# A gated graph network: later steps aggregate h - x through joined weights, on top of the first step's input gates kept in DRAM

### What is the reference?

```python
def step(h, _):
    messages = h[col] @ W_msg.T + b_msg
    agg = jax.ops.segment_sum(messages, row, num_segments=num_nodes)
    gi = agg @ W_ih.T + b_ih
    gh = h @ W_hh.T + b_hh
    i_r, i_z, i_n = jnp.split(gi, 3, axis=-1)
    h_r, h_z, h_n = jnp.split(gh, 3, axis=-1)
    r = jax.nn.sigmoid(i_r + h_r)
    z = jax.nn.sigmoid(i_z + h_z)
    n = jnp.tanh(i_n + r * h_n)
    h_new = (1.0 - z) * n + z * h
    return (h_new, None)
h, _ = jax.lax.scan(step, x, None, length=5)
return layernorm(x + h)
```

### What was edited?

In step 0 (`first_gates`) the products of W_ih with the first aggregate are made alone, ScalarE copies them from PSUM to SBUF (`keep_gi`) and they are stored to DRAM; W_hh h is then added in PSUM. For each leg of the later steps they are loaded back, and ScalarE writes them into the three PSUM banks (`set_seeds`), on which the gate products accumulate. The messages of the later steps are h - x: TensorE only transposes a tile of h (its last tile is multiplied by the identity), VectorE subtracts x instead of adding a bias, and the parts are scaled as they are made. W_ih W_msg is made once by one more product and one more copy. The ScalarE pieces that are expanded within step 0 come one leg earlier.

```diff
@@ -79,7 +79,7 @@
 GATES_AT_LAST = 3
 BY_ACT = (2, 5, 8, 11)
 
-RING_IN_FIRST = {1: (2,), 2: (5,), 3: (8,)}
+RING_IN_FIRST = {0: (2,), 1: (5,), 2: (8,)}
 
 
 def gnn_kernel(nc, x, src, dst, w_msg, b_msg, w_ih, w_hh, b_ih, b_hh, out):
@@ -192,6 +192,8 @@
         diff = pre_n
         gate_z = [work("gate_z0"), work("gate_z1")]
         agg = [work("agg0"), work("agg1")]
+
+        seeds = later.next("seeds", [P, 2, 3, LONG], F32)
         apart = Row(max(later.offset, counting.offset))
         AT_FIRST = apart.offset
         first = apart.next("first", [P, NP], F32)
@@ -243,13 +245,14 @@
         arena = sb("arena", [P, (end[0] + ARENA - nc.sbuf_base + LINE) // 4], F32)
         hT = sb("hT", [P, NP], F32)
         ident = sb("ident", [P, P], F32)
-        wT = sb("wT", [P, 7, P], F32)
+        wT = sb("wT", [P, 10, P], F32)
         bmsg = sb("bmsg", [P, H], F32)
         small = sb("small", [P, 44], F32)
 
         b_two = sb("b_two", [P, H], F16)
         b_rest = sb("b_rest", [P, H], F32)
         ones_two = sb("ones_two", [P, P], F16)
+        zeros_two = sb("zeros_two", [P, P], F16)
         assert arena is not None
         PS = ctx.enter_context(nc.psum_tensor("PS", [P, BANKS, BANK], F32))
 
...
@@ -500,6 +512,20 @@
                     for side in range(1 if q in STORED_TOO else 2):
                         to, data = placing(p, side)
                         sp.dma_start(to, data).then_inc(stored[k % len(stored)], 16)
+                for b in range(LEGS):
+                    for g in range(3):
+                        sp.wait_ge(gi_kept, 3 * b + g + 1)
+                        sp.dma_start(gi_first[:, g, leg_at(0, b):leg_at(0, b) + cols(0, b)],
+                                     seeds[:, b % 2, g, 0:cols(0, b)]).then_inc(gi_stored[b % 2][g], 16)
+                for g in range(3):
+                    sp.wait_ge(gi_stored[0][g], 16 * (LEGS - LEGS // 2))
+                    sp.wait_ge(gi_stored[1][g], 16 * (LEGS // 2))
+                for t in range(1, STEPS):
+                    for b in range(LEGS):
+                        done = t * LEGS + b
+                        if done >= LEGS + 2:
+                            sp.wait_ge(seeds_set, done - LEGS - 1)
+                        sp.dma_start(seeds[:, done % 2, :, 0:cols(t, b)], span_of_all(gi_first, t, b)).then_inc(seeds_in[done % 2], 16)
             with sp.Else():
                 sp.dma_start(g_dst[0:DR, :], dst_2d).then_inc(gs_src_in, 16)
                 sp.dma_start(g_src[0:DR, :], src_2d).then_inc(gs_src_in, 16)
...
@@ -610,8 +637,13 @@
                 for k in range(2 * u, 2 * u + width(u)):
                     for side in range(2 if k == KT - 1 else 1):
                         n = rows(k)
-                        mm = pe.matmul(PS[side * n:(side + 1) * n, msg_bank(t, u), k % 2 * H:(k % 2 + 1) * H],
-                                       hT[:, k * P:k * P + n], wT[:, 6, :], start=t > 0, stop=True, skip_group_check=t == 0)
+                        to = PS[side * n:(side + 1) * n, msg_bank(t, u), k % 2 * H:(k % 2 + 1) * H]
+                        if t == 0:
+                            mm = pe.matmul(to, hT[:, k * P:k * P + n], wT[:, 6, :], start=False, stop=True, skip_group_check=True)
+                        elif k == KT - 1:
+                            mm = pe.matmul(to, hT[:, k * P:k * P + n], ident[:, :], start=True, stop=True)
+                        else:
+                            mm = pe.transpose(to, hT[:, k * P:k * P + n], ident[:, :])
                 mm.then_inc(msg_made, 1)
 
             def turn_nodes(i):
@@ -632,6 +664,11 @@
                 for n, g in enumerate(W_PARTS[i]):
                     mm = pe.transpose(PS[:, W_BANK, n * P:(n + 1) * P], w_raw[:, g, :], ident[:, :])
                 mm.then_inc(w_turned, 1)
+
+            def join_weights():
+
+                pe.wait_ge(w_kept, len(W_PARTS))
+                pe.matmul(PS[:, W_BANK, 0:3 * P], w_raw[:, 6, :], wT[:, 0:3, :], start=True, stop=True).then_inc(w_turned, 1)
 
             def turn_back(g):
                 if g >= 2:
...
@@ -760,36 +799,62 @@
                     wide(KT - 1, j).then_inc(first_made, 1)
                 last_leg(KT - 1).then_inc(first_made, 1)
 
-                def gates(t, b, units=()):
+                RZ = ((0, R_BANK), (1, Z_BANK))
+
+                def first_gates(b, units):
+
+                    hb = span(hT[:, :], 0, b)
+                    gb = span(first[:, :], 0, b)
+                    w = cols(0, b)
+                    if b == 0:
+                        pe.matmul(PS[:, HN_BANK, 0:w], wT[:, 5, :], hb, start=True, stop=True)
+                        pe.wait_ge(kept_by_act, 2)
+                        pe.wait_ge(kept_by_dve, 1)
+                    elif b == 1:
+                        pe.wait_ge(kept_by_act, 4)
+                        pe.wait_ge(kept_by_dve, 3)
+                    if b:
+                        pe.wait_ge(rz_ready, b)
+                    if b == LEGS - 1:
+                        pe.wait_ge(pre_ready, b)
+                        for bank in (R_BANK, Z_BANK, IN_BANK):
+                            pe.matmul(PS[:, bank, 0:LONG], zeros_two[0:2, :],
+                                      ones_two[0:2, 0:LONG // 4].unsqueeze(1).to_broadcast([2, 4, LONG // 4]),
+                                      start=True, stop=True)
+                    for g, bank in RZ:
+                        pe.matmul(PS[:, bank, 0:w], wT[:, g, :], gb, start=b < LEGS - 1, stop=True,
+                                  skip_group_check=True).then_inc(gi_made, 1)
+                    for u in units:
+                        message(1, u)
+                    for g, bank in RZ:
+                        pe.wait_ge(gi_kept, 3 * b + 1 + g)
+                        mm = pe.matmul(PS[:, bank, 0:w], wT[:, 3 + g, :], hb, start=False, stop=True, skip_group_check=True)
+                    mm.then_inc(rz_made, 1)
+                    if b:
+                        pe.wait_ge(pre_ready, b)
+                        pe.matmul(PS[:, HN_BANK, 0:w], wT[:, 5, :], hb, start=True, stop=True)
+                    pe.matmul(PS[:, IN_BANK, 0:w], wT[:, 2, :], gb, start=b < LEGS - 1, stop=True,
+                              skip_group_check=True).then_inc(n_made, 1)
+
+                def gates(t, b):
+
                     done = t * LEGS + b
                     hb = span(hT[:, :], t, b)
                     w = cols(t, b)
-                    gb = agg[b % 2][:, 0:w] if t else span(first[:, :], t, b)
-
-                    if done == 0:
-                        pe.wait_ge(kept_by_act, 2)
-                        pe.wait_ge(kept_by_dve, 1)
-                    elif done == 1:
-                        pe.wait_ge(kept_by_act, 4)
-                        pe.wait_ge(kept_by_dve, 3)
-                    if done:
-                        pe.wait_ge(rz_ready, done)
-                    for g, bank in enumerate((R_BANK, Z_BANK)):
-                        pe.matmul(PS[:, bank, 0:w], wT[:, 3 + g, :], hb, start=True, stop=False)
-                    if t:
-                        pe.wait_ge(agg_kept, done - LEGS + 1)
-                    for g, bank in enumerate((R_BANK, Z_BANK)):
-                        mm = pe.matmul(PS[:, bank, 0:w], wT[:, g, :], gb, start=False, stop=True)
+                    gb = agg[b % 2][:, 0:w]
+                    pe.wait_ge(seeds_set, done - LEGS + 1)
+                    for g, bank in RZ:
+                        pe.matmul(PS[:, bank, 0:w], wT[:, 3 + g, :], hb, start=False, stop=True, skip_group_check=True)
+                    pe.wait_ge(agg_kept, done - LEGS + 1)
+                    for g, bank in RZ:
+                        mm = pe.matmul(PS[:, bank, 0:w], wT[:, THROUGH + g, :], gb, start=False, stop=True, skip_group_check=True)
                     mm.then_inc(rz_made, 1)
-                    for u in units:
-                        message(t + 1, u)
-                    if done:
-                        pe.wait_ge(pre_ready, done)
                     pe.matmul(PS[:, HN_BANK, 0:w], wT[:, 5, :], hb, start=True, stop=True)
-                    pe.matmul(PS[:, IN_BANK, 0:w], wT[:, 2, :], gb, start=True, stop=True).then_inc(n_made, 1)
+                    pe.matmul(PS[:, IN_BANK, 0:w], wT[:, THROUGH + 2, :], gb, start=False, stop=True,
+                              skip_group_check=True).then_inc(n_made, 1)
 
                 for b in range(LEGS):
-                    gates(0, b, IN_FIRST.get(b, ()))
+                    first_gates(b, IN_FIRST.get(b, ()))
 
                 def product(t, b, e):
 
...
@@ -917,6 +982,11 @@
                 nc.scalar.activation(wT[:, g:g + n, :], PS[:, W_BANK, 0:n * P].rearrange("p (g h) -> p g h", g=n),
                                      ACT.Copy).then_inc(w_kept, 1)
 
+            def keep_joined():
+                act.wait_ge(w_turned, len(W_PARTS) + 1)
+                nc.scalar.activation(wT[:, THROUGH:THROUGH + 3, :], PS[:, W_BANK, 0:3 * P].rearrange("p (g h) -> p g h", g=3),
```

(80 more changed lines are left out.)

### What did one profiled run look like?

How to read it: one execution, slowest core, us unless ns; L and a number is a source line. 1 busy time by engine, 2 the same in 40 slices (tenths; PEclk the granted TensorE clock), 3 DMA queues, 4 the chain that set the end, 5 groups by cost and what they waited for, 6 DMA issues and landing times.

```text
span 613.1 us, 8546 instructions
## 1 busy us (share of the span) xinstructions
PE 574.8 (94%) x3090; PEld 327.8 (53%) x3090; DVE 334.7 (55%) x623; ACT 322.3 (53%) x577; POOL 285.5 (47%) x398
## 2 busy tenths in 40 slices
PE   4779998999999999999999999999999999999992
PEld 3665665654555455556555555655555654444461
DVE  5869999986578233337423234732333661243476
ACT  3559898895553444445443335533444544444464
POOL 5012222220403576754567654476566555666520
PEclk9899999999999999999999999999999999999997
DMA  6026967984000000000000000000000000000012
GB/s 171 16 71 122 129 128 126 132 130 55 0 2 0 1 0 1 0 1 0 2 2 0 1 0 1 1 0 1 0 2 0 2 1 0 1 0 1 0 49 60
DMA packets 32220, 18.55 MB, mean 30 GB/s; under 512 B 4657, under 2 KB 31256, under 8 KB 32176
## 3 DMA queue, kind: packets, MB, share of 16 engines
q1 hardware_dynamic: 29050, 13.91, 13.0%
q0 software_dynamic: 1856, 3.90, 3.0%
q10 hardware_dynamic: 1270, 0.16, 0.2%
HBM read 2.84 MB, written 1.60 MB: 7 GB/s over the span
## 4 chain that ended last, share of the span: by engine, by line
PE 76%; ACT 8%; DMA 7%; DVE 6%; issue 1%; SPq 0%; DVEq 0%; ACTq 0%
PE PS L801 39%; PE PS L778 9%; PE PS L782 9%; DMA A<-stage 6%; PE PS L613 5%; PE PS L789 4%; PE PS L788 4%; ACT spread L1020 4%; PE PS L718 4%; PE PS L709 2%; ACT stage L1008 2%; DMA bmsg<-in_L_gnn_b_msg 1%; DVE hot_key L1351 1%; DVE parts L1183 1%; DVE hot_row L1358 1%
## 5 line engine op out<-in xcount | busy, mean ns | idle before, releaser
L572 POOL CAST ring<-A 128x896 f16<-128x896 uint8 (+9 forms) x324 | 249.3, 807 | 200.0 <-PE PS L801 184.5
L801 PE MATMUL PS<-ring,parts 128*128 128x448 f16 (+3 forms) x1372 | 269.9, 352 | 2.6 <-DVE parts L1183 1.9
L801 PEld LDWEIGHTS PS<-ring,parts 128*128 128x128 f16 x1372 | 133.6, 98 | 128.8 <-issue 10.7
L1401 DVE SCALAR_TENSOR_TENSOR pre_n<-PS,small,gate_r 128x448 f32<-128x448 f32 (+3 forms) x35 | 23.9, 682 | 206.4 <-PE PS L789 206.4
L1072 ACT ACTIVATE ring<-A 128x896 f16<-128x896 uint8 (+10 forms) x144 | 105.7, 772 | 0.1
L1055 ACT ACTIVATE gate_r<-PS,small 128x448 f32<-128x448 f32 (+3 forms) x35 | 22.1, 632 | 143.4 <-PE PS L782 143.4
L718 PE MATMUL PS<-spread,parts 128*128 128x448 f16 x294 | 71.5, 352 | 6.5 <-ACT spread L1020 6.2
L1020 ACT ACTIVATE spread<-A 128x1056 f16<-128x1056 uint8 (+1 forms) x75 | 70.7, 949 | 10.8 <-DMA A<-stage 10.8
L563 POOL DMA_DIRECT2D A<-stage x50 | 26.7, 535 | 97.6 <-ACT stage L1008 96.0
L778 PE MATMUL PS<-hT,wT 128*128 128x448 f32 (+3 forms) x140 | 58.4, 539 | 0.0
L709 PEld LDWEIGHTS PS<-hot_row,hot_key 128*128 128x128 bf16 x588 | 45.4, 126 | 23.2 <-ACT stage L1008 10.6
(11 more groups left out here) (152 smaller groups left out, 496.1 us busy)
## 6 DMA issues: line engine op xcount, KB each, us to landing
A<-stage SPq DMA_DIRECT2D x150, 66.0 KB, 3.6
A<-stage POOLq DMA_DIRECT2D x50, 66.0 KB, 3.7
out<-y SPq DMA_DIRECT2D x4, 256.0 KB, 2.4
y<-in_x SPq DMA_DIRECT2D x3, 256.0 KB, 7.0
y<-in_x SPq DMA_DIRECT2D x2, 384.0 KB
out<-y SPq DMA_DIRECT2D x2, 192.0 KB, 2.0
edges_dst<-in_dst SPq DMA_DIRECT2D x1, 195.3 KB
w_raw<-in_L_gnn_W_ih SPq DMA_DIRECT2D x1, 192.0 KB, 4.4
```

Of the source, the lines that this page charges most:

```text
L572: last = nc.gpsimd.tensor_copy(to, data)
L801: mm = pe.matmul(PS[:, AGG_BANKS[(t * LEGS + b) % 2], 0:cols(t, b)], parts[:, k, part, :], ring[:, SLOT_OF[at_piece] % SLOTS, k % 2, 0:col ...
```

### How fast was the old version?

| | |
|---|---|
| time, median of 3 runs | 615.34 us (614.61 to 616.04) |
| the profiled execution's own time | 614.99 us |
| its span | 613.1 us |
| TensorE busy | 574.8 us, 94% of the span, granted clock 0.989 of full |
| VectorE, ScalarE, GpSimd busy | 334.7, 322.3, 285.5 us |
| share of the chain that ended last | TensorE 76%, ScalarE 8%, DMA 7%, VectorE 6% |

### What happened to the run time?

The kernel now needs 2.9% more time.

The changed kernel takes 634.9 us (median of 4 runs, 633.08 to 636.57) against 615.69 us for the kernel before in the same comparison. The ratio is 1.0292, with a 95% interval from 1.0262 to 1.0323: slower by about 19 us. The profiled executions have spans of 613.1 and 632.5 us, which differ by 19.4 us. The variants further down were timed in a later comparison, in which the kernel before took 617.59 us (median of 20, 614.64 to 620.60); their ratios are to that median.

The account below looks back on a forecast made before the run. The prediction took TensorE to bound the kernel where the change acts. It summed 10 us (waits at piece 11), 3 (seeds through DRAM) and 4 (step 0), less 6 (transposes), to 11 us slower: 625 us, range 613 to 635.

Parts of the forecast that it names:

- a 3 us term for a wait that did not occur: Step 1's first leg: the first seeds must go to DRAM and back before piece 11, 3 us lost.
- The copy takes 1.2 us and delays piece 11 by about 0.5 us in legs 1 to 5: Legs 1 to 5 of each later step: TensorE waits about 0.5 us for piece 11, 20 legs, 10 us lost.
- Step 0 becomes a loop of TensorE and ScalarE: Step 0: copies between products make a leg 5.5 to 6.5 us, zeroing of the last leg serialises, 4 us lost.
- The transposes give back 6 of 10.6 us: Messages of four steps: 48 units save 0.22 us each, 10.6 us; 6 counted, as VectorE and ScalarE pace leg 6.
- The sum, 11 us: Whole kernel: 10 + 3 + 4 - 6 = 11 us slower; slower was given 0.77.
- The other side, 608 us: Copy fits piece 11's slack, transposes save full 10.6 us, step 0 loses 3 to 4: 608 us; faster had 0.16.

Follow-up runs that it names:

- no joined weights: The changed kernel without the product W_ih W_msg and its copy by ScalarE in the counting stage; 634.61 us, ratio 1.0290 to the kernel before.

### Why the prediction had the direction right and the size too small

The forecast was 625 us, about 11 us slower; the kernel took 634.9 us, 19 slower, at the very end of the stated range (613 to 635). That the range held it is in part luck: a 3 us term for a wait that did not occur stood in for a larger loss at another place that was not foreseen.

The main cause: ScalarE copies the first step's input gates (the seeds) into PSUM (1.27 us for 3 x 448 columns) between tanh and the expansion of piece 11. A leg is a stretch of 448 target nodes, which TensorE works off in 13 pieces; ScalarE expands pieces 2, 5, 8 and 11. TensorE now reaches piece 11 before it is expanded. TensorE's waits for ScalarE's pieces rose from 0.6 us (1 wait) to 16.7 us (21 waits). With nothing changed but that the copy stands behind the expansion, the kernel took 617.9 us instead of 634.9, which is 0.04% more than the kernel before in its own comparison (617.6 us; interval -0.25 to +0.32%). The traces put 17.0 us on the place of the copy, 11.7 in legs 1 to 5 of the steps and 5.3 in the first legs.

By the Trainium skill, "PSUM — Partial Sum Buffer", section "Engine vs sequencer instructions", the queues of ScalarE, VectorE and GpSimd are strictly first in, first out. The trace agrees: ScalarE was free to expand piece 11 from 221.13 us, and started it at 222.34, behind the copy.

Point by point:

- *The copy takes 1.2 us and delays piece 11 by about 0.5 us in legs 1 to 5, 10 us in all.* The mechanism is right. The copy took 1.27 us, and a leg went from 13.78 to 14.35 to 14.45 us, so the delay is about 0.6 us: 9.2 us over the 15 such legs of steps 1 to 3. The five of the last step do not follow it: four lose 0.1 to 0.2 us each, and the fifth 1.4, where ScalarE also has the instruction of 1.28 us (L1022) between the copy and piece 11. Together the 20 legs lost 11.7 us.
- *The seeds must come back from DRAM before piece 11 of step 1's first leg, 3 us, once.* This step failed. In that leg the copy followed the last message part without a wait for DRAM (that part ended at 206.55 us, the copy began at 206.57). But the first leg of every step pays: there ScalarE still makes the last message parts, then copies (1.29 us), then expands piece 11. The stretch up to piece 11 takes 11.16 us with the copy ahead and 9.84 with it behind, 1.3 us in each of four steps, 5.3 us. The prediction looked for a late piece 11 only in legs 1 to 5.
- *Step 0 becomes a loop of TensorE and ScalarE, 4 us.* Right in kind, too small: a leg takes 5.6 us where it took 5.4 (180.48 to 186.09), the first and the last legs more, and the gates of step 0 took 39.5 us instead of 35.3. The transposes save 8 x 0.22 = 1.8 us in it, so that the copies and the zeroing cost about 6 us before that. In the traces of the three variants with the same step 0 (the copy moved, no reload, no joined weights) it took 41.0 us, as TensorE's granted clock fell to half for some 3 us behind its wait for the zeroing of the last leg.
- *The transposes give back 6 of 10.6 us.* Right: alone they took the kernel from 617.6 to 611.3 us (4 to 9 us by the interval), and the trace from step 0's gates shows 6.1. In leg 6 only about 1 us of 2.2 remains, since VectorE paces the messages there (one wait of 1.1 to 1.2 us in each leg 6).
- *The sum, 11 us.* On the 615.3 us of the kernel before it makes 626, not 625. From the first gates of step 0 on, the traces show 11.7 for legs 1 to 5, 5.3 for the first legs, 6.0 for step 0 and 0.4 at the end, less 6.1 for the transposes: 17.3, and the two traces differ there by 17.4 (475.6 against 458.2). The remaining 2.0 us lie in the counting stage. With the product W_ih W_msg left out, the time was the same (634.6), and the start of the gates varies by more than 2 us between executions. So that part is not shown to come from the change.
- *The other side, 608 us, if the copy fits into the slack.* With the copy behind piece 11 it does fit, yet the time is only that of the kernel before: of the 10.6 us of the transposes only 6.1 are on the path, and step 0 spends those.

### What carries over to other kernels?

An engine that is busy for 53% of the span, as ScalarE was here, can still be late at one point: before giving it work, find the next hand-over behind the place of insertion, and compare the new work with the slack up to that hand-over, in every kind of leg. Then look whether the work can stand behind the hand-over; here one moved line was worth 17 us. A saving on the bounding engine counts only up to the pace of the engine that next consumes its output: here 6.1 of 10.6 us.

### What was not expected of the hardware?

The start of step 0's gates varied between single executions from 154.95 to 159.67 us, also between two kernels whose counting stages are the same: 154.95 in the kernel before, 157.88 in the kernel with the transposes alone. Of these 2.9 us, 2.7 arose between 38 and 50 us of the span (VectorE's fourth and seventh `hot_key` instructions began at 38.2 and 46.8 us in the first and at 38.3 and 49.6 in the second). In that stretch TensorE's granted clock differed. From 40 to 44 us it was 1.00 in the first, that is 2.4 GHz, and 0.50 in the second, 1.2 GHz, and four message products on the chain took 0.64 us in the first and 1.15 in the second:

```profile
39.44 0.64 PE PS L613 x4
```

```profile
40.94 1.15 PE PS L615 x4
```

The clock also fell in step 0 of the kernels with the copies. Ahead of the last leg TensorE stood still for 1.53 us, waiting for VectorE, then zeroed the banks. In the changed kernel the clock stayed at 1.00 behind that; in the kernel with the moved copy it was 0.50 from 191 to 194 us. The four products that follow, first in the changed kernel, then with the moved copy:

```profile
191.39 1.67 PE PS L825 x4
```

```profile
190.76 2.96 PE PS L825 x4
```

The kernel without the reload and the one without the joined weights show the same fall at this place, so three of the four executions paid 1.5 us for it. The kernel before has no such wait, and its clock was 1.00 throughout step 0. What decides in which execution the clock falls is not shown. Differences of 2 us in the total say little here unless the trace is read stage by stage.

A middle leg, in contrast, took 13.78 us in the traces of all four kernels without the break. The reload of 672 KB per leg (median 4.4 us from issue to landing) next to such a leg left no mark on its time.
